# The order of the state's and the output's matmuls at the end of a recurrent step

**Profiler page.** The page is one execution under the profiler, slowest core; times in us unless marked ns, Lnnn a source line. Parts: engine busy times, 40 slices in busy tenths (PEclk is TensorE's granted clock), DMA queues, the critical chain, the costliest instruction groups (busy, mean ns, idle before and its releaser), DMA issues.

```text
span 2033.1 us, 31507 instructions; the slowest of 8 cores (2027.3 to 2033.1 us)
## 1 busy us (share of the span) xinstructions
PE 1987.2 (98%) x9552; PEld 896.2 (44%) x9552; DVE 869.8 (43%) x1411; ACT 771.8 (38%) x1267; POOL 528.0 (26%) x723
## 2 busy tenths in 40 slices
PE   5999999999999999999999999999999999999998
PEld 2444444444444444444444444444444444444443
DVE  2567777777777777655102212320321223113202
ACT  3567655666666766640412104003022031040130
POOL 3322233222232223224700050330500501404200
PEclk9999999999999999999999999999999999999999
DMA  9947563657545454578447065173380570651631
GB/s 157 177 145 184 162 177 110 168 168 194 170 148 143 128 134 130 165 188 197 129 125 186 1 166 145 39 177 96 87 195 29 137 174 11 166 135 52 177 103 63
DMA packets 193840, 276.46 MB, mean 136 GB/s; under 512 B 111392, under 2 KB 136224, under 8 KB 191200
## 3 DMA queue, kind: packets, MB, share of 16 engines
q1 hardware_dynamic: 189776, 253.04, 45.1%
q0 software_dynamic: 3904, 21.40, 6.5%
HBM read 215.83 MB, written 54.53 MB: 133 GB/s over the span
## 4 chain that ended last, share of the span: by engine, by line
PE 92%; DMA 3%; DVE 2%; ACT 2%; issue 1%; DVEq 0%; POOL 0%; SPq 0%; ACTq 0%; POOLq 0%
PE r L778 22%; PE r L723 11%; PE r L550 10%; PE r L643 10%; PE r L621 9%; PE o L746 7%; PE r L746 7%; PE pt L746 3%; PE psc L746 3%; PE r L693 2%; PE o L673 2%; DMA mem<-WfcT 1%; PE o L678 1%; DMA wts<-Wk 1%; PE o L760 1%
## 5 line engine op out<-in xcount | busy, mean ns | idle before, releaser
L887 ACT ACTIVATE mem<-r,cols 128x512 bf16<-128x512 f32 x256 | 198.9, 777 | 798.3 <-PE r L778 798.3
L778 PE MATMUL r<-mem,wts 128*128 128x512 bf16 x2048 | 443.5, 379 | 0.6 <-ACT mem L887 0.6
L778 PEld LDWEIGHTS r<-mem,wts 128*128 128x128 bf16 x2048 | 200.3, 98 | 242.4 <-issue 1.0
L485 POOL TENSOR_SCALAR lnc<-lnc 128x1 f32<-128x1 f32 x64 | 33.1, 517 | 831.5 <-DVE lnc L1041 732.9
L643 PE MATMUL r<-wts,mem 128*128 128x512 bf16 x1024 | 242.6, 380 | 3.6 <-DVE mem L920 2.6
L621 PE MATMUL r<-wts,mem 128*128 128x512 bf16 x1024 | 241.9, 379 | 0.0
L550 PE MATMUL r<-mem,wts 128*128 128x512 bf16 x1024 | 236.1, 385 | 4.7 <-DVE mem L912 2.2
L723 PE MATMUL r<-wts,mem 128*128 128x512 bf16 x1024 | 222.2, 379 | 0.0
L1060 DVE TENSOR_TENSOR mem<-r,mem 128x512 f32<-128x512 f32 x64 | 44.2, 691 | 376.3 <-PE r L723 376.3
L746 PE MATMUL r<-mem 128*128 128x512 bf16 x640 | 190.8, 379 | 0.8 <-DVE mem L1078 0.8
L746 PE MATMUL o<-mem 128*128 128x512 bf16 x640 | 190.6, 379 | 0.6 <-DVE mem L1078 0.6
(11 more groups left out here) (95 smaller groups left out, 2108.9 us busy)
## 6 DMA issues: line engine op xcount, KB each, us to landing
mem<-wpj_s SPq DMA_DIRECT2D x120, 512.0 KB, 3.6
mem<-WfcT SPq DMA_DIRECT2D x64, 512.0 KB, 4.9
mem<-WpjT SPq DMA_DIRECT2D x64, 512.0 KB, 4.2
og_s<-mem SPq DMA_DIRECT2D x128, 128.0 KB, 4.4
mem<-xin SPq DMA_DIRECT2D x32, 512.0 KB, 7.1
y<-mem SPq DMA_DIRECT2D x31, 512.0 KB, 5.2
mem<-Wo SPq DMA_DIRECT2D x16, 512.0 KB, 5.6
wfc_s<-mem SPq DMA_DIRECT2D x32, 256.0 KB, 3.0
```

What stands on the lines that cost most here:

```text
L778: mm = e.matmul(out=R[o % 2][:], lhsT=wfc[:, k * 4096 + o * 128:k * 4096 + (o + 1) * 128], rhs=x1T[:, k * 512:(k + 1) * 512], start=(k == ...
L887: e.activation(out=h1[:, o * 512:(o + 1) * 512], in_=R[o % 2][:], func=AF.Gelu, scale=col(C_SF), bias=col(C_BFC + o)).then_inc(s["ac_h"], 1)
```

**Timings so far.**

- time before, median of 3 (range): 2036.21 us (2036.2 to 2038.23)
- the profiled execution: its own time / span of the slowest core: 2034.72 / 2033.1 us
- TensorE matmul busy, share of the span: 1987.2 us, 98%
- VectorE / ScalarE / GpSimd busy: 869.8 / 771.8 / 528.0 us
- 250 to 500 us of the span: TensorE / VectorE / ScalarE busy: 244.47 / 191.52 / 157.73 of 250 us
- 500 to 750 us: TensorE / VectorE / ScalarE busy: 245.95 / 183.15 / 166.74 of 250 us

**Reference program.**

```python
def step(S, inp):                       # one chunk of one head; 256 keys, 512 values
    q_c, k_c, v_c, g_c = inp
    b = jnp.cumsum(g_c, axis=2); b_last = b[:, :, -1:, :]
    q_g = q_c * jnp.exp(b) * scale
    k_intra = k_c * jnp.exp(-b);  k_state = k_c * jnp.exp(b_last - b)
    scores = jnp.where(mask, einsum(q_g, k_intra), 0.0)
    o = einsum(scores, v_c) + einsum(q_g, S)
    S_new = S * jnp.exp(b_last)[..., None] + einsum(k_state, v_c)
    return S_new, o
# x = layernorm(x + (rms(o) * silu(x @ Wg)) @ Wo)
# x = layernorm(x + gelu(x @ fq(W_fc).T + lora) @ fq(W_proj).T + lora)
#   fq: each weight matrix rounded to 8 bits by its largest magnitude
```

**Patch.** TensorE issues the two state matmuls of chunk u ahead of the three output matmuls, instead of behind them; the wait for the values in SBUF moves with the first that uses them. The state update on VectorE waits for the output as well as for the state's matmuls. The buffer of the values is taken as free when the output that read it is done.

```diff
                 if u >= 0:
                     tu, cu, hu = tch(u)
                     prev = before(u)
-                    if u >= 2:
-                        e.wait_ge(s["ve_og"], u - 1)
-                    if prev is not None:
-                        e.wait_ge(s["ve_st"], 2 * nst(prev))
-                        for d in range(2):
-                            b = (2 * hu + d) * 512 + cu * 128
-                            e.matmul(out=O[u % 2][:], lhsT=qg[:, b:b + 128],
-                                     rhs=St[:, (2 * hu + d) * 512:(2 * hu + d + 1) * 512],
-                                     start=(d == 0), stop=False)
-                    e.wait_ge(s["ve_scm"], u + 1)
-                    e.wait_ge(s["ac_v"], u + 1)
-                    e.matmul(out=O[u % 2][:], lhsT=scm[u % 4], rhs=vt[u % 3], start=(prev is None),
-                             stop=True).then_inc(s["pe_o"], 1)
                     if not ends(u):
                         e.wait_ge(s["ve_kt"], nst(u))
+                        e.wait_ge(s["ac_v"], u + 1)
                     for d in range(0 if ends(u) else 2):
                         if pq is not None:
                             e.wait_ge(s["ve_mg"], 2 * q_number(pq) + d + 1)
...
                         e.matmul(out=R[2 + d][:], lhsT=kt[(nst(u) - 1) % 2][:, d * 128:(d + 1) * 128], rhs=vt[u % 3],
                                  start=True, stop=True).then_inc(s["pe_kv"], 1)
+                    if u >= 2:
+                        e.wait_ge(s["ve_og"], u - 1)
+                    if prev is not None:
+                        e.wait_ge(s["ve_st"], 2 * nst(prev))
+                        for d in range(2):
+                            b = (2 * hu + d) * 512 + cu * 128
+                            e.matmul(out=O[u % 2][:], lhsT=qg[:, b:b + 128],
+                                     rhs=St[:, (2 * hu + d) * 512:(2 * hu + d + 1) * 512],
+                                     start=(d == 0), stop=False)
+                    e.wait_ge(s["ve_scm"], u + 1)
+                    if ends(u):
+                        e.wait_ge(s["ac_v"], u + 1)
+                    e.matmul(out=O[u % 2][:], lhsT=scm[u % 4], rhs=vt[u % 3], start=(prev is None),
+                             stop=True).then_inc(s["pe_o"], 1)
...
-                    if g >= 3 and ends(g - 3):
+                    if g >= 3:
                         e.wait_ge(s["pe_o"], g - 2)
-                    elif g >= 3:
-                        e.wait_ge(s["pe_kv"], 2 * nst(g - 3))
                     e.activation(out=vt[g % 3], in_=R[0][:], func=AF.Copy, bias=0.0).then_inc(s["ac_v"], 1)
...
                         e.wait_ge(s["pe_kv"], 2 * nst(u) - 1 + d)
+                        if d == 0:
+                            e.wait_ge(s["pe_o"], u + 1)
                         if prev is None:
                             e.tensor_copy(out=sl, in_=R[2 + d][:]).then_inc(s["ve_st"], 1)
```

**Effect.** About level: a run takes 0.35% more time than it did.

| | before | after |
|---|---|---|
| time, median of 20 runs each | 2037.45 us | 2042.86 us |
| ratio to before, 95% interval | | 1.0035, 1.0019 to 1.005 |
| profiled execution: span and granted clock of core 3 | 2033.1 us, 0.998 | 2040.3 us, 0.997 |
| steps 54 to 65 (median of the eight cores) | 85.8 us | 90.2 us |
| steps 57, 61 and 65 together | 40.8 us | 44.8 us |

The account below looks back on a forecast made before the run. TensorE was taken to set the pace, so only its waits matter: 5.2 + 1.3 + 1 (a guess for newly waiting steps) - 0.9 = 6.6 us at most, taken as 5.5, giving 2041.7 us, range 2036 to 2049.

Parts of the forecast that it names:

- the later state update: VectorE's state update after the output's end: starts about 0.2 us later, ends near 608.4, stays off the path, though narrowly.
- Eight waits at 0.65 us, 5.2 us: State's pair waiting for VectorE's merge in eight steps: output's 0.65 us now stands behind each wait, 5.2 us at most.
- the escape that the prediction named: Late merges in VectorE-paced runs: a longer TensorE wait removes the next, time near 2037 us; chance within 0.2% 0.37.
- Two waits for the gate's exponential, up to 1.3 us: State's pair waiting for the gate's exponential in two steps: output's 0.65 us falls behind each, 1.3 us at most.
- 0.9 us back from the output's waits for the state: Output's two waits for the state (2.5 us): each gets the pair's 0.43 us as cover, 0.9 us back.

**Why the prediction was right, and where it was not.**

The prediction said 2041.7 us, slower, because a handful of waits of the state's matmuls for VectorE's merge would now hold up the output as well. The measured ratio is 1.0035 (1.0019 to 1.005), 2042.86 us.

**The main cause, shown.** In the steps that merge a weight piece and go on to the query and key projections, the piece lands late, so VectorE's merge is late, so the state's two matmuls, which need the PSUM banks that the merge empties, wait. Before, the output's three matmuls (0.65 us) filled that time; after, they stand behind it. With the new order in those 16 steps alone the kernel took 1.0012 of the time before (1.0002 to 1.0021), 3.0 us more in the mean of all cores, and three of these steps that were read singly, 57, 61 and 65, took 44.2 us in sum, against 40.8 before and 44.8 with the whole change. With the output back in front in those 16 steps alone, and the new order everywhere else, the three steps took 41.1 us and the kernel 1.0006 of the time before (0.9996 to 1.0016), 1.6 us more in the mean of the cores. With the merge no longer reading the banks, the two orders took the same time in these steps, 37.8 and 38.1 us.

**A cost that the prediction did not have: the clock.** At some of the longer stalls TensorE's granted clock fell to its lower level for a stretch. In steps 54 to 66 of the profiled executions that happened six times on the eight cores after the change, five times with the new order in those 16 steps alone, and never before. Half of the low time taken out, the three steps took 43.0 us after the change and 43.0 with the new order in those 16 steps alone: 2.2 us over the kernel before, where 3 x 0.65 is 1.95. The clocks of all cores in the timed runs agree: one less the granted clock, times the span, is 5.3 us after the change and 3.9 before, so about 1.4 of the 6.0 us that the mean of the cores grew.

**A step that did not hold: the later state update was put off the path.** The prediction saw that the update would start about 0.2 us later, and looked for its next reader on TensorE alone. What stands behind it on VectorE is the reduction whose end lets the next weight piece be loaded; the request comes 0.29 us later (8.036 instead of 7.744 us into the step), and it feeds the very merge that TensorE waits for. With the state written to a spare slot, so that the update starts before the output is done, the request came at 7.50 us and the kernel took 2037.02 us, the time of before (ratio 1.0000), with the new order still in place. So the update's place is a lever on the loss, and that is shown. That its delay made part of the loss is not: with the request as late as after the change, but the output first in the 16 steps, the three steps took 41.1 us against 40.8, no more than noise.

**Eight waits at 0.65 us, 5.2 us: too many.** The prediction gave each of eight waits the output's whole 0.65 us. The eight waits for the merge are not eight steps. The pair waits once for each half of the merge, and the second, mostly 0.22 us, comes with the first: on core 3, where the eight were read, they lie in five steps (57, 61, 65, 73 and 77), and so do the nine on core 1. Five steps make 3.3 us. In two of those (73 and 77) the loss appeared a step earlier (72 and 76 on core 1: 1.46 and 1.41 us) and was in part given back (1.18 and 0.80 us), which is the escape that the prediction named, a longer wait that takes the next one out. In the other three the merge itself came later or the clock fell, which made up for it: 1.39, 2.32 and 1.04 us on core 1 instead of 0.65 each. So the direction and the wait were foreseen, and the size was in part luck: too many waits on one side, and on the other the clock and a loss outside these waits, of which the prediction had nothing.

**Two waits for the gate's exponential, up to 1.3 us: mis-sized.** They grew from 0.5 to 0.7 us in all. Both lie in one step (13), whose chunk is the first of its head, so that only one output matmul, 0.22 us, was there to be put behind; the next step gave the 0.23 us back.

**0.9 us back from the output's waits for the state: not there.** The prediction took the state's pair as cover for two waits of the output. These (2.5 us) became one of 1.7 us and 0.6 us of the state's pair for the same update. The one of 1.7 us is at the end of the stage, where no state pair follows, and it grew from 1.4 us, since the update it waits for came later.

**What stays open.** About 2.4 us (2.7 in the mean of the cores) lie between the two orders even when the pair is free of the merge. They were not traced to a line, and whether they come from the later state update was not tested. And the 3.0 us of the 16 steps and the 1.6 us of all others leave 1.4 of the 6.0 us without a cause, about what these means can be off together.

**What to carry to other kernels.**

When an engine meets two groups of instructions of which one may have to wait, the group that is ready goes first: its time is then hidden in the wait. Before a wait is added to an instruction off the critical path, follow what stands behind it on its own queue, down to the buffers that it frees and the transfers that they start; 0.3 us of delay there came back as a load that was asked for 0.3 us later, ahead of a wait two steps on, and an update moved 0.5 us forward took the whole loss away. Count waits by step, not by entry: two entries may be the halves of one stall. And before two timelines are compared, look at the granted clock in them: a step of the same order may be 1.7 us longer for the clock alone.

**What was not expected of the hardware.**

At some of the longer stalls TensorE's granted clock fell. On core 1 after the change the pair waited 1.62 and then 0.22 us at 462 us; the stretches around it (PE, PEld, DVE, ACT, POOL busy; granted clock; DMA share; GB/s), and the matmuls that followed:

```profile
460.00:465.00 5.00, 3.16 (x14) 1.28 (x13) 3.04 (x7) 2.69 (x6) 0.00 (x0) 0.83 0.93 285
465.00:470.00 5.00, 5.00 (x21) 2.06 (x19) 2.09 (x4) 3.37 (x6) 0.79 (x2) 0.83 0.36 122
```

```profile
463.98 4.98 PE L550 MATMUL r<-mem,wts 128*128 128x512 bf16 x16
...
469.23 3.62 PE L550 MATMUL r<-mem,wts 128*128 128x512 bf16 x16
```

Sixteen matmuls after the stall took 4.98 us, the next sixteen 3.62. A clock of 0.83 over 10 us is 2 x 5.00 x 0.17 = 1.7 us of TensorE's time, more than the 0.65 us that the reorder put behind the wait. From 463.55 to 466.54 us matmuls start 0.43 us apart, from 466.85 on 0.21 to 0.22. The section "Part 1: The HAM clock gate" of the Trainium skill's page "TensorE: Matmul & The Clock Gate" says that this gate has two states, 1.2 and 2.4 GHz, and goes by how busy TensorE has been recently; the trace agrees, with spacings of two sizes, one about twice the other, and a fall that here follows the stall. The 0.81 of cores 4 and 5 is neither level: in those 218 us their back-to-back matmuls start 0.26 us apart, and no run here shows why.

In steps 54 to 66 such a fall stood on the eight cores of one profiled execution six times after the change (on five of the cores), four times with the new order wherever a piece is merged, five with the new order in the 16 steps alone and three with it in all others; before, with the state not in place and with the pair free of the merge it never did. It makes a stall cost more than its length, and by chance: on core 1 after the change it followed the 1.62 us in step 61 and not the 1.88 us in step 65. The kernel before has it too, near 575 us on six of eight cores, in the step where core 3 waits 3.11 us for the merge; on core 1, where that wait is 3.22 us, it does not.
